# A mixture-of-experts layer on one core: three slots of expert 0 are filled from the first five token groups and computed inside the routing stage

## The diff under test

Expert 0 always gets at least three slots (`ES = 3`), filled with its pairs from the first ten tiles (`NE = 10`, five groups). If these are fewer than 384, the rest of the three slots stays empty, and expert 0's later tokens are placed behind them (`filler`). A small routing of its own for these rows (count, place, one-hot, gather) is put into the last two groups. Slots 0, 1 and 2 are then written out between the steps of the full routing on every engine; the dummy matmuls between those steps are gone. The gate is no longer applied by ScalarE when it reads a slot's result, but by GpSimd ahead of the scatter. GpSimd's gathers beyond slot 15 are spread between the first 14 scatters. The weight pieces of the next expert are split four in slot 2 and none in slots 0 and 1. The slot tables widen from 40 to 43 columns, the one-hot of columns is one instruction, and the product of one-hot and token number moves from GpSimd to VectorE.

```diff
+ES, NE = 3, 10
+NSLOT = TOPK * T // P + ES + E - 1
...
# GpSimd, in the last group
+                if not has(g + 1):
+                    pool.wait_ge(c_stored, 16 * (NE // GT))
+                    pool.wait_ge(early_gather, 1)
+                    gather_slot(0)
...
# GpSimd, after the groups
+            for s in range(ES, FIRST):
+                gather_next(s)
...
-                pool.tensor_copy(y_now, y_ring[:, ds(s & (RING - 1), 1), :].rearrange("p a d -> p (a d)"))\
-                    .then_inc(ring_free, 1)
+                pool.tensor_tensor(y_now, y_ring[:, ds(s & (RING - 1), 1), :].rearrange("p a d -> p (a d)"),
+                                   slot_gate[:, ds(s, 1)].to_broadcast([P, D]), ALU.mult).then_inc(ring_free, 1)
...
# VectorE, at the start of the last group
+            def early_places():
+
+                ahead, key, run = (early_f[:, i, 0:NE] for i in (2, 3, 4))
+                dve.wait_ge(early_chosen, 1)
+                beside(v.tensor_scalar(ahead, early_mine[:], -8192.0, 8192.0, ALU.mult, ALU.add))
+                dve.wait_ge(early_counted, 1)
+                link(v.tensor_tensor_scan(run, ones_e[:, 0:NE], ps_early[:, 1], 0.0, ALU.mult, ALU.add))
+                beside(v.tensor_scalar(filler[:], run[:, NE - 1:NE], -1.0, float(ES * P), ALU.mult, ALU.add))
+                link(v.tensor_tensor(key, ps_early[:, 0], ahead, ALU.add))
+                link(v.tensor_tensor(run, run, ps_early[:, 1], ALU.subtract))
+                link(v.tensor_tensor(early_i[:, 0], key, run, ALU.add))
...
+                beside(v.tensor_scalar(filler[:], filler[:], 0.0, None, ALU.max))
...
+                link(v.tensor_tensor(early_col, iota[:, 0:P, None].to_broadcast([P, P, NE]),
+                                     early_row[:, 1:2, :].to_broadcast([P, P, NE]), ALU.is_equal))
+                dve.sem_inc(early_hot_ready, 1)
...
+            def early_rows():
+
+                dve.wait_ge(early_placed, 1)
+                v.tensor_scalar(gather_i[:, 0:ES], ps_early_token, -1.0, 0.0, ALU.add, ALU.max).then_inc(early_gather, 1)
...
# VectorE, after the groups
+            rows_out(0, x_first)
+            take_logits(NG - 2)
+            rank(NG - 2)
+            split_low(NG - 1)
+            product(0, 0, first=True)
+            rows_out(1)
+            low_part(0, 0)
+            take_logits(NG - 1)
+            rank(NG - 1)
+            product(0, 1, first=True)
+            choices()
+            low_part(0, 1)
+            constants()
+            ranks()
+            product(1, 0)
+            rows_out(2)
+            places()
+            low_part(1, 0)
+            hot_rows()
+            product(1, 1)
+            hot_cols()
+            low_part(1, 1)
+            slot_experts()
+            product(2, 0)
+            piece_table()
+            slot_rows()
+            low_part(2, 0)
+            gate_rows()
+            product(2, 1)
+            low_part(2, 1)
+            rows_out(3)
+            total = load_total(dve)
+            places_and_gates()
+            pieces(2)
...
# in constants() and ranks()
+                beside(v.memset(per_slot[:, 0:ES - 1], 0.0))
+                beside(v.memset(per_slot[:, ES - 1:ES], float(NPC // 2)))
...
+                link(v.tensor_scalar(tile_run[:, 0, NE:NT], tile_run[:, 0, NE:NT], filler[:, 0:1], None, ALU.add))
...
# TensorE, after the groups
-            keep_warm(13)
-            flip_c(NG - 1)
-            keep_warm(4)
-            route_logits(NG - 1)
-            keep_warm(8)
...
+            flip_rows(0, early=True)
+            keep_warm(2)
+            pe.wait_ge(xt_ready, 1)
+            pe.wait_ge(lo_split, NPC - 1)
+            gate_layer(0, 0, x_first)
+            up_layer(0, 0, x_first)
+            flip_c(NG - 1)
+            flip_rows(1, early=True)
+            gate_layer(1, 0, x_first)
+            route_logits(NG - 1)
+            up_layer(1, 0, x_first)
+
+            slot_gate_up(1, 0, 0)
+            counts()
+            pe.wait_ge(lo_split, NPC)
+            slot_down(0, 0, 0)
+            slot_gate_up(1, 1, 0)
+            flip_rows(2, early=True)
+            slot_down(0, 1, 0)
+            slot_gate_up(2, 0, 0)
+            slot_down(1, 0, 0)
+            token_places()
+            slot_gate_up(2, 1, 0)
+            slot_down(1, 1, 0)
+            gate_places()
+            flip_rows(3)
```

More of the change, by code:

```diff
@@ L53 @@
 PACK = 128
+FIRST, SENT = 16, 14
 RING = 8
@@ L191, in moe_program @@
         place_f = sb("place_f", [P, NA], F32)
+        early_mine = sb("early_mine", [P, NE], F16)
+        early_i = sb("early_i", [P, 3, NE], I32)
+        early_row = sb("early_row", [P, 2, NE], F16)
+        filler = sb("filler", [P, 1], F32)
         slots_e = sb("slots_e", [P, 4, E], F32)
@@ L520, in group @@
                     back_low(g - 2)
+                if not has(g + 1):
+                    pool.wait_ge(c_stored, 16 * (NE // GT))
+                    pool.wait_ge(early_gather, 1)
+                    gather_slot(0)
                 if has(g - 1):
                     back_affine(g - 1)
+                if not has(g + 1):
+                    pool.sem_inc(ring_free, RING)
+                    for s in range(1, ES):
+                        gather_slot(s)
                 if has(g + 1):
@@ L578, in _, with gather_next @@
             gate_step(pool.tensor_tensor(vals[:, 2], both, vals[:, 1], ALU.subtract))
-            pool.wait_ge(row_hot_ready, 1)
-            pool.tensor_tensor(row_val[:, 0], row_hot, vals[:, 0:1, :].to_broadcast([P, NS, NA]), ALU.mult)\
-                .then_inc(row_token_ready, 1)
             pool.wait_ge(c_stored, 16 * NG)
             pool.wait_ge(gather_ready, 1)
-            pool.sem_inc(ring_free, RING)
-            for s in range(NS + 4):
+            def gather_next(s):
                 if s >= 4:
@@ L618, in _ @@
             pool.tensor_copy(idx_end[:], scatter_i[:, ds(ahead, 2)]).then_inc(end_copied, 1)
-            scatter(0, first=True)
-            with pool.Fori(1, ahead) as s:
+            left = list(range(FIRST, NS + 4))
+            for s in range(SENT):
+                scatter(s)
+                share = left[s * len(left) // SENT:(s + 1) * len(left) // SENT]
+                for gathered in share:
+                    gather_next(gathered)
+            with pool.Fori(SENT, ahead) as s:
                 scatter(s)
@@ L820, in _ @@
             act.sem_inc(y_ready, 1)
-            for h in range(2):
-                hidden_parts(0, h, first=True)
+            norm_c(NG - 1)
+            flip_c(NG - 1)
+            hidden_parts(0, 0, first=True)
+            c_high(NG - 1)
+            hidden_parts(0, 1, first=True)
+            hidden_parts(1, 0)
+            act.wait_ge(gate_diff, 1)
+            act.activation(gate[:, 1, :], gate[:, 0, :], ACT.Exp).then_inc(gate_exp, 1)
+            hidden_parts(1, 1)
+            gated(0)
+            for s in range(2, ES):
+                for h in range(2):
+                    hidden_parts(s, h)
+                gated(s - 1)
             total = load_total(act)
-            pieces(0)
-            act.wait_ge(out_ready, 1)
-            with act.Fori(1, total - 1) as s:
+            pieces(ES - 1)
+            with act.Fori(ES, total - 1) as s:
                 for h in range(2):
@@ L1055, in _, with link, beside, early_choice @@
             dve.sem_inc(topk_step, 6)
+            steps = 0
+            def link(ins):
+                nonlocal steps
+                steps += 1
+                ins.then_inc(route, 1)
+                dve.wait_ge(route, steps)
+            def beside(ins):
+                nonlocal steps
+                steps += 1
+                ins.then_inc(route, 1)
+            def early_choice():
+                dve.wait_ge(topk_step, NE // GT * 6 + 6)
+                link(v.tensor_scalar(early_f[:, 0:2, 0:NE], pick[:, 0:NE, :].rearrange("p t k -> p k t"), 0.0, None, ALU.is_equal))
+                v.tensor_tensor(early_mine[:], early_f[:, 0, 0:NE], early_f[:, 1, 0:NE], ALU.add).then_inc(early_chosen, 1)
@@ L1073, in group @@
                     pathway(g + 2, g - 2)
-                elif has(g - 2):
+                elif has(g + 1):
+                    rank(g - 2)
+                    early_choice()
+                else:
+                    early_rows()
                     rank(g - 2)
@@ L1115, in _ @@
[L1115 to L1124, removed]
@@ L1144, in _ @@
[L1144 to L1150, removed]
-            for k in range(TOPK):
-                cut = slice(k * NT, (k + 1) * NT)
-                v.tensor_tensor(col_hot[:, :, cut], iota_rep[:, :, cut], place16[:, 1:2, cut].to_broadcast([P, P, NT]),
-                                ALU.is_equal).then_inc(col_hot_ready, 1)
@@ L1196, in product @@
-            def product(s, h, first):
+            def product(s, h, first=False):
                 dve.wait_ge(up_done, s * 2 + h + 1)
@@ L1213, in pieces, with slot @@
                         split_low(q)
```

(140 more changed lines are left out.)

194 lines of the change are left out of this document (76 added, 118 removed).

## The computation

```python
c = cond(x, ids, ...)                      # [2048, 256]; ends in a layer norm
logits = c @ router_w.T + router_b         # [2048, 8]
topv, topi = top_k(logits, 2); gates = softmax(topv)
for e in range(8):
    w = sum(gates * (topi == e), -1)
    h = silu(c @ gate_w[e].T) * (c @ up_w[e].T)   # 1024 wide
    acc += (h @ down_w[e].T) * w[:, None]
out = x + acc
```

## Where the time went without the edit

| what | value |
|---|---|
| median of 3 runs | 483.6 us |
| profiled execution, its own time | 483.75 us |
| span of its trace | 482.0 us |
| TensorE matmul busy | 424.7 us (88%) |
| VectorE busy | 280.1 us (58%) |
| ScalarE busy | 216.1 us (45%) |
| GpSimd busy | 237.8 us (49%) |
| gate and up matmuls (L1453), with high weights | 2240 |
| gate and up matmuls (L1453), with low weights | 1120 |

### One profiled run, no edit

How to read it: one execution, slowest core, us unless ns; L and a number is a source line. 1 busy time by engine, 2 the same in 40 slices (tenths; PEclk the granted TensorE clock), 3 DMA queues, 4 the chain that set the end, 5 groups by cost and what they waited for, 6 DMA issues and landing times.

```text
span 482.0 us, 15096 instructions
## 1 busy us (share of the span) xinstructions
PE 424.7 (88%) x5194; PEld 381.4 (79%) x5194; DVE 280.1 (58%) x582; ACT 216.1 (45%) x363; POOL 237.8 (49%) x275
## 2 busy tenths in 40 slices
PE   0678879898997999999999999986999998999970
PEld 0456657676863799999999999976999998999960
DVE  2788889898529546565656555552555565343420
ACT  5613545455462034645455454542455546333320
POOL 5758876767757567654333242243332244344221
PEclk9999989899999799999999999997999999999995
DMA  8995360000014344457244524442424511211121
GB/s 288 329 405 184 101 218 31 35 22 23 22 45 153 124 150 134 172 196 174 54 125 141 145 34 137 143 118 48 119 58 145 151 22 24 24 22 22 22 22 11
DMA packets 18233, 52.93 MB, mean 110 GB/s; under 512 B 2886, under 2 KB 11462, under 8 KB 16108
## 3 DMA queue, kind: packets, MB, share of 16 engines
q1 hardware_dynamic: 9532, 36.92, 21.8%
q0 software_dynamic: 8240, 14.03, 14.8%
q10 hardware_dynamic: 432, 1.57, 0.9%
HBM read 45.83 MB, written 8.91 MB: 114 GB/s over the span
## 4 chain that ended last, share of the span: by engine, by line
PE 60%; issue 2%; DVE 1%; DMA 1%; ACT 1%; ACTq 1%; POOL 0%; DVEq 0%; POOLq 0%
PE bank L1453 38%; PE bank L1463 17%; PE bank L1440 2%; PE bank L1431 1%; PE bank L1243 1%; DMA out<-area_n,idx_end 1%; PE bank L1426 1%; DVE area_h L1201 1%; ACT w_hi L696 0%; POOL out L627 0%; DVE area_h L1206 0%; DVE w_lo L1018 0%; ACTq L696 0%; ACT area_n L809 0%; ACTq L311 0%
## 5 line engine op out<-in xcount | busy, mean ns | idle before, releaser
L1453 PE MATMUL bank<-area_h,w_hi 128*128 128x128 f16 x2240 | 194.0, 221 | 7.9 <-DVE w_lo L1018 5.6
L1453 PEld LDWEIGHTS bank<-area_h,w_hi 128*128 128x128 f16 x2240 | 153.2, 99 | 10.6 <-issue 7.2
L1453 PE MATMUL bank<-area_h,w_lo 128*128 128x128 f16 x1120 | 155.2, 221 | 0.0
L1463 PE MATMUL bank<-w_hi,area_h 128*128 128x256 f16 x560 | 103.0, 273 | 0.6 <-DVE area_h L1206 0.6
L800 ACT ACTIVATE area_h<-area_h 128x512 f16<-128x512 f32 x70 | 44.1, 630 | 117.4 <-DVE area_h L1201 104.3
L1453 PEld LDWEIGHTS bank<-area_h,w_lo 128*128 128x128 f16 x1120 | 87.0, 99 | 0.0
L1018 DVE SCALAR_TENSOR_TENSOR w_lo<-staged,w_hi (+1 forms) x64 | 60.9, 989 | 44.1 <-ACT w_hi L696 44.1
L1463 PE MATMUL bank<-w_lo,area_h 128*128 128x256 f16 x280 | 76.3, 273 | 0.0
L614 POOL DMA_INDIRECT out<-area_n,idx_now x33 | 56.5, 1713 | 27.1 <-POOL area_n L608 27.1
L606 POOL COPY idx_now<-scatter_i 128x1 int32 (+1 forms) x33 | 11.0, 334 | 113.4 <-DMA out<-area_n,idx_now 113.4
L1206 DVE TENSOR_TENSOR area_h<-area_h 128x512 f16<-128x512 f32 x70 | 48.2, 688 | 25.2 <-ACT area_h L800 25.2
(11 more groups left out here) (196 smaller groups left out, 551.1 us busy)
## 6 DMA issues: line engine op xcount, KB each, us to landing
staged<-in_moe_w SPq DMA_DIRECT2D x16, 1536.0 KB
c_rows<-w_lo SPq DMA_DIRECT2D x8, 256.0 KB, 2.2
area_h<-in_x SPq DMA_DIRECT2D x1, 1536.0 KB, 18.9
area_x<-in_x_cols SPq DMA_DIRECT2D x5, 256.0 KB, 2.8
w_lo<-in_int_w ACTq DMA_DIRECT2D x1, 768.0 KB, 6.7
w_hi<-in_mlp_w SPq DMA_DIRECT2D x1, 768.0 KB
area_x<-in_x_cols SPq DMA_DIRECT2D x1, 768.0 KB, 21.1
area_x<-c_rows,gather_i POOLq DMA_INDIRECT x40
```

What stands on the lines that cost most here:

```text
L1453: last = mm(ps[:, f * P:(f + 1) * P], part[:, col:col + P], rows[:, xp * KC + k, :], start=(i == 0), stop=(i == 3 * KC - 1))
L1463: last = mm(y, hid[:, f, :], w[:, at:at + D], start=(f + i == 0), stop=(f == FC - 1 and i == 2))
```

## Measured

Run time went down by 3.5%.

| what | before | after |
|---|---|---|
| median, measured side by side on one chip | 483.83 us (483.58 to 485.02) | 466.75 us (466.45 to 468.64) |
| ratio after/before | | 0.9652, 95% interval 0.9626 to 0.9677 |
| span of the trace | 482.0 us | 464.4 us |

A forecast was written before the change was run, and what follows sets the result against it. TensorE was taken to set the time once slots run. Slot 0 at 143.5 plus 24.6 (three slots), 10 (routing work) and 4 (stops) put slot 3 near 182 us, 12 us earlier: 472 us predicted, range 466 to 481.

The forecast's parts named there:

- Slots inside the routing: Three slots, 24.6 us, moved into TensorE's wait for routing; slot 3 then starts near 182 us, 12 us earlier.
- the stops: TensorE's waits among the three early slots, while VectorE fits its routing between halves: 4 us allowed.
- The larger product: The larger of two one-hot products placed into the three early slots: 4.77 us, less at full clock.
- Start of slot 0: Slot 0 begins near 143.5 us, not 168.66: last group about 2 us late, first gather, transpose and copy some 3 more.
- the rest follows on TensorE: After slot 3, starting 12 us earlier, the remaining work follows on TensorE; weight pieces keep two per slot.
- the other side: Expert 0 under 384 pairs in ten tiles, filler makes 36th slot, 8.2 us; VectorE's queue delays 5 us: 484.8 us; slower 0.06.
- The multiply added to GpSimd's scatters: GpSimd's scatters gain a multiply, claimed to be off the path; no size given.

## Looking back

### Why the prediction was right, and what it did not see

**The time lay in the range, but 5.3 us below the centre.** I had predicted 472 us (466 to 481) and faster with 0.91; measured are 466.75 us against 483.83. The gain is two gains. 10.1 us come from what the change is about, three slots of expert 0 computed inside the routing stage. 7.9 us come from a stop of TensorE 180 us further on, which the change removed by moving code and a weight load. The tail after the last slot's copy is 0.4 us longer. Together that is the 17.6 us by which the two traces' spans differ; the medians differ by 17.1.

**Slots inside the routing: right, 12 us predicted, 12.2 measured, and 2.1 lost again.** I took slot 3 to begin 12 us earlier. It begins at 180.12 us instead of 192.31. Of the 37.5 us from slot 0's start at 142.67, the matmuls of three slots without slot 2's down part are 22.0 us, the two one-hot products 3.0 and 5.3, logits, counts and the last group's transposes about 1.7, the slow clock in slot 0's first half (4.48 instead of 2.68) 1.8, and TensorE's stops 3.6 (2.9 of them between 158.2 and 173.6 us, where VectorE is busy 14.5 of 15.4 us). I had put 4 us on the stops, for VectorE's routing between the halves. The chain of waits of this stretch does run over VectorE, but the longest single stop of TensorE in it, 2.2 us up to 164.6 us, ended when ScalarE had read slot 0's result; ScalarE had spent 158.5 to 161.4 us on the gates' exponential, of which two table loads are 2.6 us. No run tells how much of the stop is whose. The larger product, which I expected below the 4.77 us it took before, took more, 5.31 us: the granted clock was 0.86 both times, and its matmuls have 86 columns instead of 80. I had counted slot 2's down part, 2.6 us, into the three slots both before and after; it cancels in the difference.

**Start of slot 0: right.** I had expected 143.5 us and 2 us of delay in the last group from VectorE's early routing; measured are 142.67 us and 2.0 us (the last group's statistics at 140.0 instead of 138.0). Traces differ here from one execution to the next: with only the later rhythm of the weight pieces changed, slot 0 began at 144.4 us. So the 12.2 us hold to about 2 us.

**Missed: the clock at slot 3.** The prediction let the rest follow at full pace from slot 3 on. Its first half took 4.80 instead of 2.68 us at a granted clock of 0.57, the level of 1.2 GHz in most of it. TensorE had been idle 2.9 of 15.4 us, then busy for 5.3 us with the larger product, and idle again for about half of the last 1.2 us before it. The clock was full again by the second half. That is 2.1 us.

**Missed: the stop at slot 19, which is the main reason that the kernel is 5 us faster than predicted.** I wrote that the rest follows on TensorE, as if the slots after the third only moved. In the kernel before, TensorE stood still for 5.6 us at the first slot of expert 4, and the slow clock behind it made 7.9 us of it; in the changed kernel the slot takes its normal 8.2 us. Its cause is a jump in TensorE's code: expert 3 has one slot, so its loop is jumped over. With the loop's code left out of the kernel before, and nothing else, the time was 475.8 us instead of 484.0 and the stop was gone. Against that kernel the gain of the overlapped slots alone can be estimated: 475.8 to 466.75 is 9.1 us.

The jump costs what it costs by two things, each shown by a run. One is its place in the code, counted in blocks of 256 instructions, the size of one packet of the instruction queue; the jump goes 265 instructions on, into the next block. In the kernel before it stands at place 18 of its block: there the first instruction at the target ran 6.5 us after the jump. At place 144, where the changed kernel has it, it ran 0.4 us after. Moving the code of the kernel before from 18 to 144 with 63 dummy matmuls cut the extra time of slot 19 from 7.9 to 2.0 us; moving that of the changed kernel from 144 to 18 brought up an extra of 2.8 us. The jump over the single-slot expert 6's loop shows it once more: 2.3 us from jump to target at place 57 in the kernel before, 0.4 us at place 183 with the code moved. The other thing is the traffic beside it. With one load of 1536 KB left out of the kernel before, the code packet began 1.0 us after the jump instead of 4.1, and the extra time fell from 7.9 to 4.3 us; with the weight pieces split one slot later, which takes the load off the spot, it fell to 2.7. The changed kernel has both in its favour, place 144 and no load, and pays nothing. With the load put back it pays 2.0 us, not at the jump but 103 instructions behind its target, where the next block begins. That reading fits the eight traces at this jump; that a block is asked for only when the one before it is entered is argued from them, as the traces show when a packet starts and not when it was asked for.

The Trainium skill, page "Runtime: NRT & Kernel Launch", section "Instruction fetch mechanics", says that code is refilled in 16 KiB blocks of 256 instructions, ahead and in order only, and that a taken branch to a place outside the two-block window waits for a DMA. The traces agree on the block (packets of 16384 bytes in the instruction queue) and on the wait (6.5 us from jump to target in the kernel before); here it also occurs for a target in the very next block, when the jump comes early in its own.

**My explanation also failed at first.** After the two traces I took the weight load for the cause. Two runs contradicted this: with the weight pieces and loads of the changed kernel put back to the slots where the kernel before has them, only 2.0 of 7.9 us came back, and without the load the kernel before kept a stop of 2.5 us. The next account, that at place 144 the target's block has mostly arrived and the jump still waits about 2 us for it beside the load, gave the right size for another reason: the target's first instruction came 0.4 us after the jump, and the 2 us arose one block later. Not shown is why the clock fell for a shorter time behind the stop of 2.6 us with the pieces split one slot later than behind that of 2.5 us with the load left out (2.85 against 4.48 us for the half that follows).

**Right: the other side did not occur.** Expert 0 has 558 pairs in the first ten tiles, more than 384, so the filler is zero and there are 35 slots, not 36. The multiply added to GpSimd's scatters (0.60 instead of 0.40 us) stayed off the path: the scatters keep up with the slots, and from the last slot's copy to the end it is 19.4 us against 19.0.

### What to carry to other kernels

Before predicting what an early gain is worth, walk through the whole chain behind it for single stops, and ask of each whether it depends on something that the change moves as a side effect: code addresses, or the hour of a large transfer. When a stop's named releaser had delivered long before by the program's own counts, look for a jump over code: the records of the branch and of the first instruction behind it show the wait directly, and leaving the jumped code out is a run that settles it. A whole time can hide such a stop, as another slot may give the same time back, so compare the traces slot by slot. Work that is put into an engine's waits may leave a thin stretch just before the dense part; here the clock was low behind it and 2.1 us were lost, though no run tried to fill it.

### What the runs showed of the hardware that was not expected

- **A forward jump of 265 instructions costs TensorE from 0 to 5.6 us of stop**, by its place in a 256-instruction block and by the DMA traffic beside it. From the jump to the first instruction at its target it was 0.4 to 0.5 us at places 144 and 183, 1.8 to 2.3 us at place 57, 3.4 to 3.5 us at place 18 without a weight load and 6.5 us at place 18 beside a load of 1536 KB. The 48 matmuls behind the stops of 2.5 to 5.6 us took 0.2 to 2.3 us longer at a lower clock.
- **A packet of code starts later beside a load.** At place 18 it began 0.9 to 1.0 us after the jump, and 4.1 us after it beside the load; 2.4 to 2.5 us after its start TensorE went on.
- **VectorE and GpSimd seem to slow each other.** Before, the column one-hots took 4.76 us for 2 x 2048 elements, with a GpSimd product running from 152.90 to 156.35 us; after, the same 4096 elements in one instruction took 2.28 us, and a GpSimd multiply of 16 elements, started with it, took 2.33 us, where it had taken 0.24. The timelines of GpSimd, before and after:

```profile
150.00 0.24 POOL L575 TENSOR_TENSOR gate<-gate 128x16 f32<-128x16 f32 x1
...
152.90 3.45 POOL L582 TENSOR_TENSOR w_hi<-w_hi,vals 128x1280 f16<-128x1280 f16 x1 [1.89 <-DVE w_hi L1149]
```

```profile
163.56 2.33 POOL L606 TENSOR_TENSOR gate<-gate 128x16 f32<-128x16 f32 x1
```

  The Trainium skill, page "GPSIMD Engine Reference", section "Specifications", says that GpSimd shares its SBUF interfaces with VectorE and that the two contend when a VectorE instruction has two SBUF inputs, as this one has; the two lines agree with it, but no run isolates it.
